# An LSTM's input projection reaches the accumulators by ScalarE and a row mask instead of by TensorE transposes

### What does this kernel compute?

```python
# mixer: a1, b1, a2, b2 are made once from cond (layernorm, MLP)
mid = gelu(x @ base_down + (x @ a2) @ b2.T)
x = x + x + mid @ base_up + (mid @ b1) @ a1.T
# LSTM: Wx and Wh are [512, 2048]
xz = x @ Wx + b
for t in range(1024):
    ai, af, ao, ag = split(xz[:, t] + h @ Wh)
    c = sigmoid(af) * c + sigmoid(ai) * tanh(ag)
    h = sigmoid(ao) * tanh(c)
    y[:, t] = x[:, t] + h
```

### Which lines change?

The roles in the projection are swapped: a tile of 128 tokens (16 steps x 8 batch rows) is the weight, and 512 columns of `wx_m` stream. ScalarE copies the result out (`xz_ev`), GpSimd adds the bias, and 4 DMAs turn the rows into `seeds`, where rows 32q + 8j + b hold step j of a group of four. Each step, ScalarE overwrites each PSUM bank with 256 columns of `seeds`, scaled by a mask of ones and zeros per row that leaves only the current step's eight rows. `h_st` now has four buffers, one for each step of a group. TensorE's loop body grows from two blocks to four. The initial state is added to the first seeds.

```diff
-        xz = take(P, 2, 4, TB // 2, P)
+        seeds = take(P, 8, 2, 256)
+        xz_ev = [take(P, D) for _ in range(2)]
-        h_st = sb("h_st", [P, 2, KC, 4 * NB], F16)
+        h_st = sb("h_st", [P, 4, KC, 4 * NB], F16)
...
+                def send_rows(u, buf, q, chunk_at):
+                    for a in range(KC):
+                        sp.dma_start(seeds[32 * q:32 * q + 32, chunk_at + a], xz_ev[buf][32 * a:32 * a + 32, :].rearrange(
+                            "p (h c) -> p h c", h=2)).then_inc(ld_seed[buf], 16)
...
+                def add_bias(u, buf, q):
+                    pool.wait_ge(ev_ok, u + 1)
+                    pool.sem_inc(pace["pool"], 1)
+                    rows = xz_ev[buf].rearrange("p (h g r) -> p h g r", h=2, g=G)
+                    nc.gpsimd.tensor_tensor(rows, rows, bias_r[:].rearrange("p (g q h r) -> p q h g r", g=G, q=KC, h=2)[:, q],
+                                            ALU.add).then_inc(biased, 1)
...
                     for s in range(TB):
                         if s % YT == 0:
                             y_sum(n, s // YT)
+                        if s % KC == 0:
+                            add_bias(n * (2 * KC) + (KC + s // KC), s // KC & 1, s // KC % KC)
                         keep_h(s, (n & 1) * TB + s, n * TB + s)
...
-                def project(m, s):
-                    turn, kb = s // KC, s % KC
...
-                    for i in range(2):
-                        mm = nc.tensor.matmul(
-                            proj_bank[i][:, 0:TOK], wx_l[:, kb, 2 * turn + i, :],
-                            x2s[:, bass.ds((m & (XS - 1)) * KC + kb, 1), :].rearrange("p a t -> p (a t)"),
-                            start=(kb == 0), stop=(kb == KC - 1))
+                def project(u, at_x2, kb, q, half, first=False):
+                    buf = q & 1
+                    if kb == 0 and not first:
+                        pe.wait_ge(ev_ok, u - 1)
+                    tokens = x2s[:, KC * at_x2 + kb, P * half:P * half + P]
+                    mm = nc.tensor.matmul(proj_bank[buf][:], tokens, wx_m[:, kb, D * q:D * (q + 1)],
+                                          start=(kb == 0), stop=(kb == KC - 1))
...
-                def inject(buf, pair_at, t):
-                    for half in range(2):
-                        pe.wait_ge(zt_ok[half], t + 1)
-                        for gp in range(2):
-                            nc.tensor.matmul(z_bank[half][:, gp * P:(gp + 1) * P], xz[:, buf, 2 * half + gp, pair_at, :],
-                                             ident[:], start=(gp == 0), stop=True, is_transpose=True, skip_group_check=True)
...
-                for s in range(TB):
-                    project(0, s)
+                pe.wait_ge(x2_ok, KC)
+                for u in range(KC + 1):
+                    for kb in range(KC):
+                        project(u, 0, kb, u % KC, u // KC, first=(u < 2))
...
-                with nc.Fori(0, NBLK // 2, engines=[mybir.EngineType.PE], hint_back_edge=True) as r:
+                with nc.Fori(0, NBLK // XS, engines=[mybir.EngineType.PE], hint_back_edge=True,
+                             head_slot={mybir.EngineType.PE: HEAD}) as r:
...
-                            if par == 0:
-                                inject(blk, s // 2, t)
+                            pe.wait_ge(seed_ok[0], t + 1)
                             pe.wait_ge(h_ok[0], t + 1)
-                            recur(par, 0, (0, 1))
-                            recur(par, 1, (0,))
+                            recur(s % 4, 0, (0, 1))
+                            pe.wait_ge(seed_ok[1], t + 1)
+                            recur(s % 4, 1, (0,))
...
+                def take_projection(u, buf, sent):
+                    act.wait_ge(proj_ps, u + 1)
+                    if sent is not None:
+                        act.wait_ge(ld_seed[buf], 16 * KC * sent)
+                    nc.scalar.activation(xz_ev[buf], proj_bank[buf][:], ACT.Identity, scale=proj_s).then_inc(ev_ok, 1)
+                def seed(half, t, s):
+                    nc.scalar.activation(z_bank[half][:, 0:256], seeds[:, s // 4 % 8, half, :], ACT.Identity,
+                                         scale=turn_mask[:, s % 4:s % 4 + 1]).then_inc(seed_ok[half], 1)
+                def next_seed(half, t, s):
+                    if (s + 1) % 16 == 0 and half == 0:
+                        for buf in range(2):
+                            act.wait_ge(ld_seed[buf], (t + 1) * (2 * KC) + 2 * KC * 16)
+                    act.wait_ge(zt_ok[half], t + 1)
+                    seed(half, t + 1, s + 1)
...
                             gates(0, t)
+                            next_seed(0, t, s)
                             out_gate(0, t)
                             gates(1, t)
                             cell_tanh(0, t)
+                            next_seed(1, t, s)
                             out_gate(1, t)
                             cell_tanh(1, t)
```

More of the change, by code:

```diff
@@ L42, in lowrank_mixer_then_lstm @@
     TT = TOK // P
+    ARENA = 26900
     BPT = NB // TT
@@ L84, in lowrank_mixer_then_lstm @@
         own = sb("own", [2 * BR, NB, TB], F32)
-        bias_z = sb("bias_z", [P, NCB], F32)
-        h0_z = sb("h0_z", [P, NCB, NB], F32)
+        turn_mask = sb("turn_mask", [P, 4], F32)
+        mask_part = sb("mask_part", [P, 16], F32)
+        bias_r = sb("bias_r", [P, NG4], F32)
+        h0_rows = sb("h0_rows", [P, 2, 256], F32)
         w_scale = sb("w_scale", [P, 1], F32)
@@ L119, in lowrank_mixer_then_lstm @@
         a2_n = take(P, KC, BR)
+        early = at[0]
         a1_n = take(P, KC, 2, BR)
@@ L122, in lowrank_mixer_then_lstm @@
         a2_t = take(BR, D)
+        gam, bet, cond_l = (arena[0:NB, early + D * i:early + D * (i + 1)] for i in range(3))
         cond_sb = take(NB, D)
-        cond_l = take(NB, D)
-        gam = take(NB, D)
-        bet = take(NB, D)
         cn = take(NB, D)
@@ L180, in lowrank_mixer_then_lstm @@
         wlo_ok = sem("wlo_ok")
-        bz_ok = sem("bz_ok")
+        ld_br = sem("ld_br")
+        br_ok = sem("br_ok")
+        mask_ok = sem("mask_ok")
         h0_zero = sem("h0_zero")
-        h0_tr = sem("h0_tr")
         cond_l_ok = sem("cond_l_ok")
@@ L248, in _ @@
                 pool.wait_ge(ld_own, 16)
+                pool.wait_ge(ld_br, 16)
+                pool.wait_ge(ws_step, 7)
+                nc.gpsimd.tensor_scalar(bias_r[:, 0:3 * D], bias_r[:, 0:3 * D], z_units[:, 0:1], 0.5, ALU.mult,
+                                        ALU.mult).then_inc(br_ok, 1)
+                nc.gpsimd.tensor_scalar(bias_r[:, 3 * D:], bias_r[:, 3 * D:], z_units[:, 0:1], None,
+                                        ALU.mult).then_inc(br_ok, 1)
                 pool.wait_ge(wlo_ok, 2 * KC)
@@ L363, in _ @@
                     for g in range(G):
-                        src = wx32[:, kb, g * D:(g + 1) * D].rearrange("p (q h r) -> p h q r", q=KC, h=2)
-                        dst = wx_l[:, kb].rearrange("p (h u q) (v r) -> p h u q v r", h=2, u=2, v=2)
-                        nc.vector.tensor_scalar(dst[:, :, g // 2, :, g % 2, :], src, 0.5 if g < 3 else 1.0, None,
+                        src = wx32[:, kb, g * D:(g + 1) * D].rearrange("p (q h r) -> p q h r", q=KC, h=2)
+                        dst = wx_m[:, kb].rearrange("p (q h g r) -> p q h g r", q=KC, h=2, g=G)
+                        nc.vector.tensor_scalar(dst[:, :, :, g, :], src, 0.5 if g < 3 else 1.0, None,
                                                 ALU.mult).then_inc(wx_ok, 1)
@@ L385, in _ @@
                     act.dma_start(b1_sb, bias1.rearrange("(c p) -> p c", p=P)).then_inc(ld_bias, 16)
-                bv = b.rearrange("(u v q h r) -> h u q v r", u=2, v=2, q=KC, h=2)
-                for h in range(2):
-                    for gp in range(2):
-                        act.dma_start(brow[8 * h + 4 * gp:8 * h + 4 * gp + 4, :].rearrange("q (v r) -> q v r", v=2),
-                                      bv[h, gp]).then_inc(ld_bias, 16)
+                act.dma_start(bias_r[:], b.partition_broadcast(P)).then_inc(ld_br, 16)
                 act.dma_start(bias_u, bias2.rearrange("(w p r) -> p w r", p=P, r=R)).then_inc(ld_bias2, 16)
@@ L531, in lowrank_mixer_then_lstm @@
         parts_ok = pair("parts_ok")
-        xz_zero = sem("xz_zero")
+        z_init = sem("z_init")
+        seed_ok = pair("seed_ok")
+        ld_seed = pair("ld_seed")
+        biased = sem("biased")
+        ev_ok = sem("ev_ok")
         hs_ok = sem("hs_ok")
@@ L600, in store_y @@
                     sp.sem_inc(y_free[tt], 1)
+                def send_rows(u, buf, q, chunk_at):
+                    for a in range(KC):
+                        sp.dma_start(seeds[32 * q:32 * q + 32, chunk_at + a], xz_ev[buf][32 * a:32 * a + 32, :].rearrange(
+                            "p (h c) -> p h c", h=2)).then_inc(ld_seed[buf], 16)
                 sp.wait_ge(xT_ok, KC)
                 load_x(sp, 2, 0)
+                for u in range(KC):
```

(99 more changed lines are left out.)

80 lines of the change are left out of this document (29 added, 51 removed).

### What did one profiled run look like?

How to read it: one execution, slowest core, us unless ns; L and a number is a source line. 1 busy time by engine, 2 the same in 40 slices (tenths; PEclk the granted TensorE clock), 3 DMA queues, 4 the chain that set the end, 5 groups by cost and what they waited for, 6 DMA issues and landing times.

```text
span 4149.3 us, 186212 instructions
## 1 busy us (share of the span) xinstructions
PE 3996.3 (96%) x75725; PEld 3202.8 (77%) x75725; DVE 2731.7 (66%) x14932; ACT 1543.0 (37%) x6815; POOL 474.4 (11%) x1305
## 2 busy tenths in 40 slices
PE   4899999999999999999999999999999999999998
PEld 1477777877777887777787777778777778877776
DVE  3256666666666666666666666666666666666666
ACT  0033333333333433333333333333333333333333
POOL 0101111111111111111111111111111111111111
PEclk7999999999999999999999999999999999999999
DMA  9400000000000000000000000000000000000000
GB/s 289 164 10 8 11 13 14 11 13 13 5 14 13 13 11 13 14 5 14 13 11 13 13 10 9 14 13 10 13 13 6 12 13 13 11 14 13 6 13 18
DMA packets 90918, 93.09 MB, mean 22 GB/s; under 512 B 9625, under 2 KB 79257, under 8 KB 89025
## 3 DMA queue, kind: packets, MB, share of 16 engines
q1 hardware_dynamic: 86800, 76.62, 6.4%
q0 software_dynamic: 608, 4.26, 0.4%
q10 hardware_dynamic: 2640, 0.08, 0.0%
HBM read 63.56 MB, written 17.30 MB: 19 GB/s over the span
## 4 chain that ended last, share of the span: by engine, by line
PE 90%; DVE 5%; issue 1%; ACT 1%; POOL 0%; DVEq 0%; POOLq 0%
PE bank L729 45%; PE bank L716 25%; PE bank L677 6%; PE bank L699 6%; PE bank L741 5%; DVE zt L874 2%; PE bank L682 1%; PE bank L704 1%; DVE z L879 1%; PE bank L665 1%; PE bank L689 1%; DVE parts L886 1%; ACT gt L800 1%; DVE h_st L915 0%; DVE h_st L902 0%
## 5 line engine op out<-in xcount | busy, mean ns | idle before, releaser
L729 PE MATMUL bank<-wh_hi,h_st 128*32 128x256 f16 x32768 | 1867.1, 274 | 51.5 <-DVE h_st L915 51.3
L729 PE MATMUL bank<-wh_lo,h_st 128*32 128x256 f16 x32768 | 1858.1, 273 | 2.0 <-issue 1.7
L874 DVE STREAM_TRANSPOSE zt<-bank 128x256 f32<-128x256 f32 x2048 | 912.5, 446 | 745.1 <-PE bank L729 738.5
L800 ACT ACTIVATE gt<-z 128x64 f32<-128x64 f32 x2048 | 524.9, 256 | 2066.3 <-DVE z L879 1919.6
L716 PE MATMUL bank<-arena,wx_l 128*128 (+1 forms) x4224 | 1191.2, 404 | 5.1 <-issue 3.1
L729 PEld LDWEIGHTS bank<-wh_hi,h_st 128*32 128x32 f16 x32768 | 874.9, 96 | 342.3 <-DVE h_st L915 316.3
L716 PEld LDWEIGHTS bank<-arena,wx_l 128*128 128x128 f32 x4224 | 717.2, 189 | 281.9 <-issue 222.6
L729 PEld LDWEIGHTS bank<-wh_lo,h_st 128*32 128x32 f16 x32768 | 880.4, 97 | 20.8 <-issue 5.7
L641 POOL COPY arena<-hc 128x32 f32 x1024 | 247.0, 241 | 3460.5 <-DVE hc L907 3460.5
L886 DVE SCALAR_TENSOR_TENSOR parts<-gt 128x32 f32<-128x32 f32 x2048 | 393.7, 192 | 242.1 <-ACT gt L800 242.1
L811 ACT ACTIVATE tc<-gt 128x16 f32<-128x16 f32 x2048 | 424.1, 207 | 276.2 <-DVE gt L893 276.2
(11 more groups left out here) (108 smaller groups left out, 1441.4 us busy)
## 6 DMA issues: line engine op xcount, KB each, us to landing
arena<-in_L_cond_W_dram SPq DMA_DIRECT2D x16, 2048.0 KB, 17.1
arena<-in_x_dram SPq DMA_DIRECT2D x140, 128.0 KB, 3.1
out_dram<-arena SPq DMA_DIRECT2D x264, 64.0 KB, 1.8
arena<-in_L_cond_Wh_dram SPq DMA_DIRECT2D x4, 1024.0 KB, 20.9
arena<-in_L_cond_Wx_dram POOLq DMA_DIRECT2D x4, 1024.0 KB, 21.9
arena<-in_L_cond_W_dram SPq DMA_DIRECT2D x1, 1024.0 KB, 5.8
arena<-in_L_cond_base_up_dram SPq DMA_DIRECT2D x1, 1024.0 KB, 9.9
based<-in_L_cond_base_down_dram SPq DMA_DIRECT2D x4, 256.0 KB, 17.7
```

The costliest lines, as they stand in the source:

```text
L729: mm = nc.tensor.matmul(z_bank[n_half][32 * q:32 * q + 4 * NB, 0:256], h_st[:, parity, kb, :], wh_v[part][:, kb, :, q, 64 * n_half:64 * n_ ...
L800: nc.scalar.activation(gt[half][:, 0:8, :], z[half][:], ACT.Tanh, scale=gate_s).then_inc(gt_ok[half], 1)
L874: nc.vector.transpose(zt[half][:].rearrange("p a b -> p (a b)"), z_bank[half][:, 0:256]).then_inc(zt_ok[half], 1)
```

### How fast was the old version?

| what | value |
|---|---|
| timed runs, median (lowest to highest) | 4156.32 us (4150.59 to 4158.8) |
| profiled execution: its own time, its span | 4151.06 us, 4149.3 us |
| TensorE busy; weight loads busy | 3996.3 us (96%); 3202.8 us (77%) |
| VectorE, ScalarE, GpSimd busy | 2731.7 us (66%), 1543.0 us (37%), 474.4 us (11%) |
| chain that ended last | PE 90%, DVE 5%, issue 1%, ACT 1% |
| `recur` matmuls (L729), high and low part | 1867.1 us and 1858.1 us busy |
| projection's matmuls (L716), x4224 | 1191.2 us busy, 404 ns each |
| `inject` transposes (L741), x2048 | 307.2 us busy, 273 ns each |
| granted TensorE clock | 0.991 of full speed |

### What happened to the run time?

Change in run time: +4.0%.

| kernel | median (lowest to highest) | ratio to before |
|---|---|---|
| before | 4155.67 us (4150.59 to 4158.8) | 1 |
| changed | 4319.74 us (4318.88 to 4324.13) | 1.0399 (95% interval 1.0384 to 1.0415) |

The change costs 164 us, 4%. The recurrent loop, from the first turn of a bank to the last, took 3897.3 us before (235.3 to 4132.6 us) and takes 4069.6 us now (231.6 to 4301.2 us). So the loss is in the loop, and the start gained only some 4 us.

What follows compares the result with a forecast made beforehand. The recurrent chain (3.71 us a step) and TensorE's queue (3.79 us) were taken to bound the loop. Savings of some 36 us and perhaps 5 to 10 us gave 4110 us; 8 us for GpSimd made 4118 us, range 4070 to 4190 us.

Steps and rivals of the forecast that it cites:

- What taking the transposes away is worth: Even steps of the loop: without transposes, 0.08 us less in about 14 steps in each of 32 blocks, some 36 us.
- the chain's 3.71 us: Loop step where little else is queued: recurrent matmuls through VectorE and ScalarE and back, the floor for an even step.
- GpSimd's cost: Bias add every fourth step, about 1.5 us, slowing VectorE: eight hits of 0.1 us a block, 26 us; 8 us taken.
- The even steps of the changed kernel: Loop steps freed of transposes: claimed to fall from 3.79 us to 3.71 us.
- The seeds, called the strongest way to the other side: ScalarE's seed writes delay gates or tanh by 0.1 us in 1024 steps: about 4210 us; chance of slower overall 0.20.
- The start: Before the loop: 32 rounds of projection shrink to five units of four matmuls, perhaps 5 to 10 us saved.

### Why was the prediction wrong?

**The main cause.** The prediction was 4118 us, faster by 1%; the kernel took 4319.74 us, slower by 4%. GpSimd's bias add holds up one VectorE instruction on the recurrence's chain by about a microsecond in four steps of every block: an addition that takes 0.22 us took 1.30 us, and ended 0.09 us after the bias add. With GpSimd's output sum moved two steps later, so that the bias add no longer slid behind it into the middle of the chain, the kernel took 4175.6 us. That is 144 of the 164 us. Some 10 us of the 144 came by way of TensorE's clock: in 10 of the 32 blocks the step behind the block's first hold ran partly at the 1.2 GHz level (granted clock 0.68 to 0.76 over the step), after TensorE had stood idle, 2.21 us in the case looked at. With the bias add left out altogether the kernel took 4172.4 us in its one run, so that the add itself is nearly free. Most of the 21 us that are left above the kernel before (4154.2 us) stand in the three later steps of a block that make the output sum: 3.99 us instead of 3.78, some 20 us.

**What taking the transposes away is worth: right.** The prediction had an even step fall from 3.79 us to the chain's 3.71 us, 36 us in all, though the transposes keep TensorE busy for 307 us. The kernel before with its transposes left out took 4121.0 us, 33 us less, with even steps of 3.71 us.

**GpSimd's cost: the step that failed.** The prediction saw the danger, by an addition of 0.57 us beside GpSimd's work, and priced it at "eight such hits of 0.1 us a block", of which it took 8 us. Both the size and the places were wrong. The hold is not a share of the load: an addition that met the start of the bias add was held to its end, 1.30 us. The 0.57 us said so already. That addition began in the kernel before at 2064.00 us, beside a GpSimd addition of 0.72 us from 2063.76 to 2064.48 us, and ended at 2064.57 us, the same 0.09 us behind it. It was long by what was left of GpSimd's instruction, so a longer one, met at its start, had to cost more than 0.1 us. And what counts is where the add lands. The prediction reckoned its length (about 1.5 us; it is 1.29) but not its place in GpSimd's queue. In every second of its steps it stands behind the output sum, 0.86 + 0.20 + 0.85 us long, and so begins 1.24 us after the first bank's turn (1.44 us in the first step of a block), right where VectorE's two-input instructions stand. In the other steps it begins 0.67 us ahead of that turn, and those steps take the ordinary 3.80 us. The term should have been 4 hits of 1.1 to 1.3 us in each of 32 blocks, some 154 us by the means of all blocks, in place of the 8 us.

The Trainium skill, "GPSIMD Engine Reference", section "Specifications", puts it thus: the SBUF interfaces are shared with VectorE, with "contention with DVE instructions in a 2-port perf mode or with two SBUF inputs". The trace agrees: the instructions held were the addition of high and low part (z) and the product behind the gates (parts), with two inputs from SBUF each, while the turn of a bank, whose input is in PSUM, took its ordinary 0.45 us beside the bias add (at 2042.14 us, with the output sum moved; the add ran from 2041.47 to 2042.75 us).

**The even steps of the changed kernel did not fall to 3.71 us: a miss of the same prediction, hidden behind the first.** They take 3.80 us, as the kernel stands, because TensorE's first recurrent matmul starts 0.15 us after its h instead of 0.06 us. It carries two semaphore waits, for h and for ScalarE's seed; the seed's had long been met (one written by 2006.07 us, with its h done at 2006.96 us). With the seed's wait moved ahead of the mixer's matmuls, the steps with one mixer matmul took 3.71 us. That move alone also made the steps with two mixer matmuls 0.08 to 0.14 us longer. With the wait on the mixer's last matmul and the output sum moved, the kernel took 4121.7 us: 54 us came from the wait's place, 43 us of it from these steps. The prediction looked at what each wait waits for, not at how many stand on the instruction that restarts the chain.

**The seeds, called the strongest way to the other side: not what happened.** They were to delay the gates or the cell's tanh by 0.1 us a step. The chain did get 0.09 us longer, but by the seed's semaphore on TensorE and not on ScalarE. A seed takes 460 ns, more than the 370 ns reckoned, and still fits: in both kernels the last h of a step starts 2.71 us after the first bank's turn. That the kernel with all its seeds can take 4121.7 us fits this.

**The start: right in kind, a little less in size.** 5 to 10 us were expected; the first turn of a bank comes 3.7 us earlier.

What stays open: why an instruction with two waits restarts later. That the wait's place costs this is shown; whether it is the second wait as such, or that it is the load which takes it, was not told apart. Open too is why TensorE stands idle at the end of its loop once the seed's wait is moved (for 2.69 us in the case looked at; some 14 us over the kernel of 4121.7 us), and what of a GpSimd instruction holds VectorE. Its additions held z to their end, but its scaling with one input (L651, 0.85 us, at 2077.53 us) let a z go after 0.42 us, 0.37 us before it ended itself.

### What carries over to other kernels?

- When an engine off the chain gets new work, draw its queue for the worst step: what stands in front of the new instruction decides where it lands, and one place can be free while another costs the whole length of it.
- In a case like this one, put GpSimd's work on SBUF beside VectorE's waits and PSUM reads, not beside its two-input SBUF instructions on a chain. One instruction that is held a microsecond shows as a few per cent in the mean of its group; look at the longest one.
- The instruction that restarts a chain did best here when it waited for the last thing alone. Put a wait that is met early on an instruction before it, but not on one whose weight load would otherwise run in another's shadow.

### What did the runs show of the hardware?

- A VectorE addition of two SBUF inputs (128x64) that began 0.09 us after a GpSimd addition of 128x512 took 1.30 us instead of 0.22, until 0.09 us after that ended; a smaller instruction (128x32) that began 0.20 us after one took 1.11 us instead of 0.19.
- The same GpSimd addition ahead of the first z (2041.47 to 2042.75 us) left a z at 2042.63 us at 0.23 us. The two agree: a held z ended 0.09 us after GpSimd's addition, and this one, begun 0.12 us before that end, would end some 0.10 us after it unheld.
- After 2.21 us in which TensorE stood idle, its granted clock fell from 1.00 to 0.50 (2018 to 2020 us), and the step with the low clock took 4.78 us instead of 3.80. Behind the held steps of 5.07 us, in which the mixer's matmuls were queued, the next step took the ordinary 3.80 us.
- A matmul with a wait for h and a wait long met started 0.15 us after h; with the wait for h alone, 0.06 us in the kernel before. In whole steps that is 3.80 against 3.71 us.
- A wait on a matmul whose weights would be loaded under the running one cost about 0.1 us, where TensorE was the limit (1.05 against 0.95 us from the mixer's first matmul to the next recurrent load).
- The turning of rows through 1040 DMAs of 64 KB raised the DMA's mean from 22 to 37 GB/s, and cost nothing that these runs show: all of them were in the kernel of 4121.7 us.
